# Five sequences in flight instead of four in a two-layer decoder kernel, with one query product, norms on VectorE and no own tile for the maxima

## The chip, the cores and the metric

The kernel runs on one NeuronCore of a Trainium2 chip. The metric is the device time of one execution in microseconds (us). All inputs lie in HBM at the start, and the output is written back to HBM.

## What is computed

64 independent sequences of 128 tokens with 128 channels pass through two decoder layers, in float32. Cut to its stages, each sequence `x` goes through:

```python
# layer 0
x = ln(x + mamba(x))                      # 32 heads: in-projection, causal conv of 4 taps + silu,
                                          # segment sums, decay exp, SSD products, gate, out-projection
x = ln(x + attention(x, ctx, 16 heads))   # ctx: 120 context tokens of the sequence, with a mask
x = ln(x + moe(x))                        # 8 experts (computed for all tokens), top-2 gate
# layer 1
x4 = ln(x + causal_attention(x, 16 heads))
xa = ln(x4 + own_output_product(x4)) * g1 + b1
xb = ln(xa + attention(xa, ctx, 8 heads)) * g2 + b2
x5 = ln(x4 + ln(xb + mlp(xb)) * g3 + b3)
for cell in range(6):                     # a small graph of attention cells, each feeds the next ones
    node[cell + 1] = edge(node[..]) + attention(q, k, v from earlier nodes, 8 heads)
x6 = ln(x5 + ln(node[6]) * gc + bc)
```

One sequence needs 133 items of work in a fixed order, among them nine attentions and eight norms of the plain form `(y - mean) * rstd`.

## The kernel before

The host side lays weights and inputs out; the device program has no Python-side loop over sequences. `chain()` lists the 133 items of one sequence as (kind, what, how far ahead it may overlap). An item has one or more parts, each on one engine (PE is TensorE, DVE is VectorE, ACT is ScalarE, POOL is GpSimd): `engine_times` names the engines and gives them costs, and `schedule` simulates the queues with these costs and returns one fixed order of parts for each engine. That order is written into the program; nothing is chosen at run time. Semaphores carry the dependences.

Four sequences (`SLOTS = 4`) are in flight at once, each at another stage: `SPLIT` gives the item at which each slot's sequence is cut. The program is three bodies: `FILL` starts four sequences, `STEADY` (a hardware loop of 15 trips) finishes the four older ones and starts four newer ones, `DRAIN` finishes the last four. At the end of a body every engine drains, SyncE (SP) clears the semaphores and lets the engines go on (`end_trip`, `end_body`).

PSUM is a ring of seven banks of 512 columns (`RING = 7`) and a bank `acc`. `psum_jobs` says how many banks an item needs; PE claims a bank (`claim`), fills it, and ACT or DVE reads it out (`arrived`, `read_out`). All matmuls are issued by the helper `mm` (L821), so nearly all matmul rows of the profile have that line.

What the change touches:

- An attention (`kind == "qkv"`) needs queries in several copies, in each of which only every second (8 heads) or every fourth head's rows (16 heads) are not zero. Before, the weights themselves are spread by the host (`by_head`) or at the start by DVE (L1467), and each copy is a matmul of its own: four for 16 heads (a bank of their own, job `queries`), two for 8 heads. ACT copies each out of PSUM with its bias (L1245, L1262; L1252 is one instruction of 512 columns).
- A norm (`kind == "norm"`) is one POOL instruction (L1355), behind two small POOL instructions that make `rstd` (L1348, L1350). PE then transposes the result (`turn_x`, L977), which waits for it.
- DVE does the conv taps (L1565), maxima of scores (L1642), attention scaling (L1648, L1649), residuals (L1542) and statistics (L1516, L1517). POOL does the silu products (L1394, L1395, of 512 columns) and the causal mask (L1385).
- `top_T` holds the transposed maxima, in an SBUF tensor of its own. `big` is the working area, 32 tiles of 128x128 for each slot.

## Time and profile before

| what | value |
|---|---|
| three runs | 7104.47, 7106.34 (median), 7122.68 us |
| profiled execution | 7120.76 us, its span 7119.0 us |
| mean granted clock of TensorE | 0.927 of full speed |
| PE busy | 6111.4 us |
| DVE, ACT, POOL busy | 4400.2, 4291.3, 3805.2 us |

The span is from the first to the last recorded instruction; 1.76 us of the execution lie outside it. A trip is counted from SP's first load of `x_in_T` in a body to that in the next. Float32 matmuls stand as two records each in the profile, transposes and bf16 matmuls as one. Matmuls overlap one another, so a group's busy time is the union and less than its count times its mean.

### The profile page before, as it was taken

The page shows a single profiled execution, that of the slowest core. Times are in us where ns is not written, and L with a number is a line of the kernel's source. Part 1 is how long each engine was busy: PE and PEld are TensorE (multiplying, and loading weights), DVE is VectorE, ACT ScalarE, POOL GpSimd, SP SyncE. Part 2 cuts the span into 40 slices and gives each one's busy share as a digit, 9 for nine tenths or more (in the row PEclk, how much of TensorE's full clock was granted, in tenths as well). Part 3 has the DMA queues.
Part 4 walks back from the last instruction along what each step waited for, and adds up shares of the span by engine and source line. Part 5 has one row for each costly group of instructions (what it writes and reads, how often), then busy time and mean ns, then how long its engine had stood idle before and what let it go on. Part 6 is the DMA issues. An engine that isn't in the chain of part 4 may idle for free. (4 is left out here: it accounts for less than half of the span.)

```text
span 7119.0 us, 193365 instructions
## 1 busy us (share of the span) xinstructions
PE 6111.4 (86%) x74851; PEld 4985.6 (70%) x74851; DVE 4400.2 (62%) x15011; ACT 4291.3 (60%) x12545; POOL 3805.2 (53%) x5065
## 2 busy tenths in 40 slices
PE   5888888888888888898888988889888888888887
PEld 4776777767777777677776777767777777777776
DVE  6558476574755747567475664747658476574753
ACT  4457475665756657566574655747566475665754
POOL 4546546364563645646456464654746546364561
PEclk8899999999999999899998999999899999999998
DMA  2000000000000000000000000000000000000000
GB/s 82 2 6 4 5 4 2 7 3 6 4 2 7 3 6 4 5 4 3 6 4 5 5 2 6 4 5 5 2 6 4 5 4 2 7 3 6 4 2 3
DMA packets 57330, 44.71 MB, mean 6 GB/s; under 512 B 30328, under 2 KB 55296, under 8 KB 55680
## 3 DMA queue, kind: packets, MB, share of 16 engines
q1 hardware_dynamic: 56320, 31.22, 1.6%
q8 instruction: 637, 10.44, 0.6%
q14 instruction: 373, 3.06, 0.1%
HBM read 27.00 MB, written 4.19 MB: 4 GB/s over the span
## 5 line engine op out<-in xcount | busy, mean ns | idle before, releaser
L821 PE MATMUL bank<-big 32*128 32x128 f32 (+6 forms) x20006 | 1509.6, 346 | 250.5 <-DVE big L1565 80.7
L1565 DVE SCALAR_TENSOR_TENSOR big<-bank,cols,big 128x127 f32<-128x127 f32 (+2 forms) x6144 | 1618.0, 345 | 52.1 <-ACT big L1187 52.0
L1642 DVE TENSOR_REDUCE top_score<-bank 128x2 f32<-128x256 f32 (+3 forms) x2304 | 939.6, 471 | 912.3 <-PE bank L821 909.4
L821 PEld LDWEIGHTS bank<-big 32*128 32x128 f32 (+3 forms) x20006 | 985.6, 194 | 540.3 <-issue 267.5
L1394 POOL TENSOR_TENSOR tanh_v<-tanh_v,big 128x512 f32<-128x512 f32 x768 | 987.7, 1286 | 559.2 <-ACT tanh_v L1198 444.3
L1395 POOL TENSOR_TENSOR big<-tanh_v,big 128x512 f32<-128x512 f32 x768 | 975.7, 1270 | 60.2
L1348 POOL TENSOR_SCALAR rstd<-mv 128x1 f32<-128x1 f32 x640 | 152.9, 239 | 1559.6 <-DVE mv L1517 1433.0
L1187 ACT ACTIVATE big<-bank,cols 128x128 f32<-128x128 f32 x2048 | 771.3, 468 | 260.6 <-PE bank L821 259.4
L1280 ACT ACTIVATE big<-bank 128x256 f32<-128x256 f32 (+2 forms) x2048 | 674.8, 417 | 349.2 <-PE bank L821 349.0
L821 PE MATMUL bank<-big,cell_w 128*128 128x128 f32 x3840 | 647.1, 304 | 104.9 <-issue 67.5
L821 PE MATMUL bank<-x_in_T,in_w 128*128 128x128 f32 x4608 | 695.5, 298 | 45.3 <-DVE big L1565 15.8
L821 PEld LDWEIGHTS bank<-x_in_T,in_w 128*128 128x128 f32 x4608 | 616.5, 207 | 89.8 <-DVE big L1565 18.6
L821 PEld LDWEIGHTS bank<-big,cell_w 128*128 128x128 f32 x3840 | 533.0, 206 | 186.6 <-issue 89.6
L821 PEld LDWEIGHTS bank<-top_T,shape_c 32*128 32x128 f32 (+1 forms) x11264 | 566.9, 198 | 51.4 <-issue 32.1
L821 PE MATMUL bank<-top_T,shape_c 32*128 32x128 f32 (+1 forms) x11264 | 591.6, 288 | 0.0
L1262 ACT ACTIVATE big<-bank,cell_bias 128x128 f32<-128x128 f32 x1152 | 340.6, 369 | 395.8 <-PE bank L821 392.8
L1385 POOL TENSOR_TENSOR big<-big,shape_c 128x512 f32<-128x512 f32 x256 | 319.4, 1273 | 370.3 <-ACT big L1280 370.3
L1648 DVE RECIPROCAL inv<-bank 128x8 f32<-128x8 f32 (+1 forms) x576 | 122.3, 212 | 631.8 <-PE bank L1075 630.4
L821 PE MATMUL bank<-big,up_w 128*128 128x128 f32 x4096 | 510.2, 278 | 1.3 <-ACT top_T L1268 0.4
L821 PEld LDWEIGHTS bank<-big,up_w 128*128 128x128 f32 x4096 | 480.9, 193 | 15.4 <-DVE big L1676 6.7
L1593 DVE TENSOR_TENSOR ring_l<-bank,ring_l 128x512 f32<-128x512 f32 x512 | 327.9, 686 | 260.4 <-PE bank L821 260.3
L821 PE MATMUL bank<-big,head_values 128*17 128x128 f32 (+2 forms) x11264 | 460.1, 281 | 3.6 <-ACT big L1280 2.1
(177 smaller groups left out, 10946.4 us busy)
## 6 DMA issues: line engine op xcount, KB each, us to landing
x_in_T<-in_x_T SPq DMA_DIRECT2D x64, 64.0 KB, 3.0
big<-in_prep SPq DMA_DIRECT2D x1, 4096.0 KB
x_N<-in_x SPq DMA_DIRECT2D x64, 64.0 KB, 1.9
out_x<-y SPq DMA_DIRECT2D x64, 64.0 KB, 1.6
ctx_T<-in_ctx_T SPq DMA_DIRECT2D x64, 60.0 KB, 2.3
in_w<-in_w_in SPq DMA_DIRECT2D x1, 2320.0 KB
up_w<-in_up SPq DMA_DIRECT2D x1, 2048.0 KB
misc_w<-in_misc SPq DMA_DIRECT2D x1, 1860.0 KB
```

Source lines behind the costliest of these rows:

```text
L821: return pe.matmul(o, lhsT, rhs, start=start, stop=stop, skip_group_check=True)
L1187: ins = act.activation(v[:, t, :], b[:, t * P:(t + 1) * P], ACT.Identity, scale=col("taps", TAPS * ch + TAPS - 1), bias=col("conv_b", ch))
L1262: act.activation(dst[:, 0:n], b[:, i * TOK:i * TOK + n], ACT.Identity, bias=bias)
L1280: ins = act.activation(to, sc, ACT.Exp, scale=what.scale)
L1348: link(pool.tensor_scalar(rstd[:, s, 0:1], mv[:, s, 1:2], 1e-6 if name == "node" else 1e-5, None, ALU.add))
L1385: pool.tensor_tensor(causal_probs(s, h, k), probs(s, h, k), const("tri").unsqueeze(1).to_broadcast([P, k, TOK]), ALU.mult).then_inc(causal ...
L1394: link(pool.tensor_tensor(th, th, u, ALU.mult))
L1395: pool.tensor_tensor(u, th, u, ALU.add).then_inc(silu_done, 1)
L1565: ins = dve.scalar_tensor_tensor(out=v[:, t, back:], in0=b[:, t * P:(t + 1) * P - back], scalar=col("taps", TAPS * ch + TAPS - 1 - back), ...
L1593: read_out(dve.tensor_tensor(m, b[:], m, ALU.mult), ("bc", t, s, odd))
L1642: read_out(dve.tensor_reduce(tops(s, a, j), b, AX, ALU.max), job)
L1648: link(dve.reciprocal(inv[:, s, 0:a.heads], both[:, :, a.dh]))
```

## The change

Seven edits are made together:

1. `SLOTS` is 5. 64 sequences are twelve batches of five and one of four. The bodies are `FILL` (five start), `STEADY` (11 trips), `LAST` (five finish, four start) and `DRAIN` (four finish); the host pads the inputs. `RING` stays 7.
2. The `queries` jobs and the spread weights are gone: one product with the plain query weights goes to the same bank as keys and values, and ACT makes the copies with a column of zeros and ones as its scale.
3. In the 16-head cross attention ACT makes its copies only after DVE has read keys and values from that bank (`keys_read`).
4. The norm is a DVE instruction (`normalise`).
5. `top_T` lies in tile 13 of `big`; `cell_w` is a sixth smaller; the descriptor reserve in SBUF is 1024 bytes. These make room for the fifth slot.
6. `wait_once` leaves out waits that an earlier wait of that engine in the body covers.
7. `SPLIT`, `URGENCY` and several costs in `engine_times` are new, so `schedule` makes other orders.

```diff
-SLOTS = 4
-TRIPS = BATCH // SLOTS
+SLOTS = 5
+TRIPS = -(-BATCH // SLOTS)
+REST = BATCH - (TRIPS - 1) * SLOTS
+PADS = 2
...
-        return {0: (("pe", 0, 1.3), ("act", 0.65, 1.05), ("dve", 0.8, 0.6)),
-                1: (("pe", 0, 1.3), ("act", 1.09, 0.93)), 2: (("pe", 0, 0.86), ("act", 1.09, 1.05))}[what.n]
+        return {0: (("pe", 0, 0.65), ("dve", 0.88, 0.54), ("act", 0.6, 1.3)),
+                1: (("pe", 0, 0.65), ("act", 0.88, 1.8))}.get(what.n, (("pe", 0, 0.65), ("act", 0.88, 1.2)))
...
     if kind == "norm":
-        return ("pool", 0, 0.35),
+        return ("dve", 0, 0.34),
...
-SPLIT = [INDEX[at] for at in (("qkv", CELLS[2]), ("qkv", CELLS[0]), ("qkv", CROSS1), ("qkv", SELF1))]
+SPLIT = [INDEX[at] for at in (("qkv", CELLS[5]), ("lin1", None), ("own_out", None), ("qkv", SELF1), ("gate", None))]
...
-FILL, STEADY, DRAIN = Body(False, True), Body(True, True), Body(True, False)
+ALL, SOME = range(SLOTS), range(REST)
+FILL, STEADY, LAST, DRAIN = Body((), ALL), Body(ALL, ALL), Body(ALL, SOME), Body(SOME, ())
...
-        top_T = sb("top_T", [P, SLOTS, TOK])
...
+        def top_T(s):
+            return tile(s, 13)
...
+            reached = {}
+
+            def wait_once(eng, signal, n):
+
+                if reached.get(signal.num, 0) < n:
+                    eng.wait_ge(signal, n)
+                    reached[signal.num] = n
...
-                        if a.heads == 16:
-                            b = claim(("queries", n, s))
-                            for m in range(4):
-                                ins = mm(b[:, m * TOK:(m + 1) * TOK], wq[m], source)
-                            filled(ins, ("queries", n, s))
-                            b, o = claim((kind, n, s)), 0
-                        else:
-                            b, o = claim((kind, n, s)), 2 * P
-                            for m in range(2):
-                                mm(b[:, m * TOK:(m + 1) * TOK], wq[m], source)
-                        mm(b[:, o:o + a.keys], wk, src_k)
-                        filled(mm(b[0:a.keys, o + P:o + P + DM], src_v, wv), (kind, n, s))
+                            wq, wk, wv = w(f"q{n}"), w(f"k{n}"), w(f"v{n}")
+                        b = claim((kind, n, s))
+                        mm(b[:, 0:TOK], wq, source)
+                        mm(b[:, P:P + a.keys], wk, src_k)
+                        filled(mm(b[0:a.keys, 2 * P:2 * P + DM], src_v, wv), (kind, n, s))
...
+                        if a is CROSS0:
+                            act.wait_ge(keys_read[s], 1)
+                        for m in range(a.per_group):
+                            bias = (0.0 if a is SELF1 else cell_bias[:, m, a.cell:a.cell + 1] if a.cell is not None else
+                                    col(f"bq{a.n}", m))
+                            ins = act.activation(queries_T(s, a)[:, m, :], b[:, 0:TOK], ACT.Identity, bias=bias,
+                                                 scale=const(f"heads{a.heads}")[:, m:m + 1])
...
-                    if kind == "norm":
-                        dst = {"x4": x_4[s], "xa": x_a[s], "x6": y[:, s, :]}.get(what, x_N[:, s, :])
-                        pool.wait_ge(rstd_ready[s], body.stats_count(s, what))
-                        pool.tensor_scalar(dst, y[:, s, :], mv[:, s, 0:1], rstd[:, s, 1:2], ALU.subtract,
-                                           ALU.mult).then_inc(x_norm[s], 1)
...
+                def normalise(name, s, dst):
+                    dve.wait_ge(rstd_ready[s], body.stats_count(s, name))
+                    dve.tensor_scalar(dst, y[:, s, :], mv[:, s, 0:1], rstd[:, s, 1:2], ALU.subtract,
+                                      ALU.mult).then_inc(x_norm[s], 1)
```

The first place is PE's order at the start of the repeated body, where the attention cells of the older sequences stand (`big` is the working area, `cell_w` and `misc_w` are weights, `ctx_T` the context). Before:

```order
375 L821 MATMUL bank<-big,cell_w 128x128 x3
376 L821 MATMUL bank<-cell_w,big 128x128
377 L821 MATMUL bank<-big,cell_w 128x128 x3
378 L821 MATMUL bank<-cell_w,big 128x128
379 L821 MATMUL bank<-big,misc_w 128x128 x2
380 L821 MATMUL bank<-ctx_T,misc_w 128x120
381 L821 MATMUL bank<-misc_w,ctx_T 120x128
382 L821 MATMUL bank<-big 128x128 x8
383 L821 MATMUL bank<-big,misc_w 128x128 x5
384 L821 MATMUL bank<-misc_w,big 128x128
```

Of the change, same place:

```order
461 L834 MATMUL bank<-misc_w,big 128x128
462 L834 MATMUL bank<-big,misc_w 128x128 x2
463 L834 MATMUL bank<-misc_w,big 128x128
464 L834 MATMUL bank<-big,cell_w 128x128 x2
465 L834 MATMUL bank<-cell_w,big 128x128
466 L834 MATMUL bank<-misc_w,big 128x8
467 L834 MATMUL bank<-big,misc_w 128x128 x4
468 L990 MATMUL bank<-shape_c,big 128x128
469 L834 MATMUL bank<-big 128x128 x16
470 L834 MATMUL bank<-big,up_w 128x128 x16
```

A cell's run of three products of `big,cell_w` (two queries and the keys) is one of two, the run of five (four queries, keys) is one of two (row 462), and after the change a fifth sequence's expert products (`up_w`) stand near the start. The whole repeated body has 2540 matmuls before, 635 a sequence, and 3110 after, 622 a sequence.

The second place is where norms stand. Before, on POOL near the end of the repeated body:

```order
246 L1348 TENSOR_SCALAR rstd<-mv 128x1
247 L1350 TENSOR_TENSOR rstd<-rstd,minus_half 128x1
248 L1355 TENSOR_SCALAR big<-y,mv,rstd 128x128
249 L1348 TENSOR_SCALAR rstd<-mv 128x1
250 L1350 TENSOR_TENSOR rstd<-rstd,minus_half 128x1
```

Of the change, on DVE a third into the repeated body:

```order
694 L1504 BN_AGGR mv<-stats 128x2
695 L1508 TENSOR_SCALAR big<-y,mv,rstd 128x128
696 L1557 SCALAR_TENSOR_TENSOR big<-bank,cols,big 128x127 x2
...
704 L1557 SCALAR_TENSOR_TENSOR big<-bank,cols,big 128x125 x2
705 L1508 TENSOR_SCALAR x_N<-y,mv,rstd 128x128
706 L1643 RECIPROCAL inv<-bank 128x8
```

The norm has left POOL's queue for DVE's. One norm stands right behind the statistics that it needs (through POOL's two small instructions), the next one behind 18 conv taps.

## Rows read from the trace of the kernel before

**Rows 1.** The page: span, and busy time, share and instructions of each engine.

```profile
span 7119.0 us, 193365 instructions
PE 6111.4 (86%) x74851; PEld 4985.6 (70%) x74851; DVE 4400.2 (62%) x15011; ACT 4291.3 (60%) x12545; POOL 3805.2 (53%) x5065
```

**Rows 2.** Stretches: length, busy time of PE, PEld, DVE, ACT, POOL, granted clock, DMA.

```profile
0.00:69.20 69.20, 23.09 (x99) 20.80 (x100) 18.36 (x99) 1.28 (x1) 3.92 (x9) 1.00 0.53 210
69.20:401.00 331.80, 259.75 (x2752) 212.25 (x2750) 215.36 (x732) 181.98 (x475) 206.38 (x260) 0.83 0.01 1
...
3015.00:3452.00 437.00, 379.77 (x4672) 310.07 (x4672) 273.57 (x932) 268.10 (x784) 237.59 (x316) 0.93 0.02 4
...
6952.00:7119.00 167.00, 134.59 (x1901) 105.32 (x1893) 62.17 (x200) 85.56 (x305) 30.38 (x56) 0.92 0.01 3
```

**Rows 3.** Timeline of SP: first loads of trips.

```profile
401.71 0.35 SPq L745 DMA_DIRECT2D x_in_T<-in_x_T  x1
...
3015.08 0.33 SPq L745 DMA_DIRECT2D x_in_T<-in_x_T  x1
...
3451.98 0.33 SPq L745 DMA_DIRECT2D x_in_T<-in_x_T  x1
```

**Rows 4.** Timeline at the end of a trip: start, us, engine, instruction.

```profile
3012.03 0.81 POOL L1355 TENSOR_SCALAR x_N<-y,mv,rstd 128x128 f32<-128x128 f32 x1
...
3012.99 0.45 PE L977 MATMUL bank<-shape_c,x_N 128*128 128x128 f32 x1 [1.08 <-POOL x_N L1355]
...
3018.01 1.65 PE L821 MATMUL bank<-big,cell_w 128*128 128x128 f32 x6 [4.58 <-issue]
```

**Rows 5.** PE's waits in one trip, 3011.4 to 3448.3: total us, times, longest.

```profile
PE bank L977 <- POOL x_N L1355: 13.4, 9, 2.6
PE bank L821 <- DVE big L1565: 5.4, 4, 2.3
...
PE bank L821 <- issue: 4.6, 1, 4.6
...
PE bank L977 <- POOL big L1355: 1.7, 2, 1.2
```

**Rows 6.** Groups of matmuls: busy us, mean ns; and one run at full clock.

```profile
L821 PE MATMUL bank<-big,cell_w 128*128 128x128 f32 x3840 | 647.1, 304 | 104.9 <-issue 67.5 <-ACT big L1240 27.7 <-ACT big L1235 5.5
L821 PE MATMUL bank<-big,misc_w 128*128 128x128 f32 x1920 | 300.8, 304 | 19.5 <-ACT top_T L1268 11.0 <-ACT big L1233 5.4 <-PEq L729 1.3
...
71.05 2.48 PE L821 MATMUL bank<-x_in_T,in_w 128*128 128x128 f32 x20
```

**Rows 7.** Norms on POOL and DVE work in SBUF: min/median/max ns, or busy us, mean ns.

```profile
L1355 POOL TENSOR_SCALAR x_N<-y,mv,rstd x320: 795/814/822, 174.3 to 7017.0; 128x128 f32<-128x128 f32 x160
...
L1444 DVE TENSOR_SCALAR cell_w<-cell_w,rows x12: 284/288/289, 40.7 to 42.9; 128x128 f32<-128x128 f32 x12
...
L1655 DVE TENSOR_TENSOR y<-big,x_N x64: 291/294/1362, 299.8 to 6974.6; 128x128 f32<-128x128 f32 x64
...
L1655 DVE TENSOR_TENSOR y<-big,x_N 128x128 f32<-128x128 f32 x64 | 40.2, 629 | 2.2
L1394 POOL TENSOR_TENSOR tanh_v<-tanh_v,big 128x512 f32<-128x512 f32 x768 | 987.7, 1286 | 559.2 <-ACT tanh_v L1198 444.3 <-ACT tanh_v L1302 114.9
```

**Rows 8.** ACT reading PSUM: with a bias column, with bias and scale columns, 512 wide.

```profile
L1262 ACT ACTIVATE big<-bank,cell_bias 128x128 f32<-128x128 f32 x1152 | 340.6, 369 | 395.8 <-PE bank L821 392.8
L1187 ACT ACTIVATE big<-bank,cols 128x128 f32<-128x128 f32 x2048 | 771.3, 468 | 260.6 <-PE bank L821 259.4
L1252 ACT ACTIVATE big<-bank 128x512 f32<-128x512 f32 x64 | 38.3, 599 | 65.1 <-PE bank L821 65.1
```

**Rows 9.** Parts of that trip, columns as in Rows 2, and DVE's longest run in it.

```profile
3229.80:3251.70 21.90, 17.52 (x148) 16.58 (x148) 20.70 (x80) 16.59 (x50) 19.49 (x28) 0.93 0.01 2
3251.70:3273.50 21.80, 18.53 (x216) 13.83 (x215) 13.90 (x48) 10.98 (x30) 14.78 (x12) 0.76 0.00 1
...
3245.72 5.21 DVE L1565 SCALAR_TENSOR_TENSOR big<-bank,cols,big 128x125 f32<-128x125 f32 x20
```

More of the change, by code:

```diff
@@ L210, in engine_times @@
     if kind == "project":
-        return (("pe", 0, 0.25), ("act", 0.5, 0.38)) if what.cell is not None else (("pe", 0, 0.15), *residual)
+        return (("pe", 0, 0.42), ("act", 0.65, 0.36)) if what.cell is not None else (("pe", 0, 0.15), *residual)
     if kind == "causal_p":
@@ L262, in psum_jobs @@
         yield (kind, what, s)
-    elif kind == "qkv" and what.heads == 16:
-        yield ("queries", what.n, s)
-        yield (kind, what.n, s)
     elif kind in ("qkv", "turn_m", "pv", "turn_v", "turn_o", "project"):
@@ L770, in end_body, with steady @@
                     sync.sem_inc(go[name], 1)
-            def steady(i):
-                body = STEADY
+            def steady(body, i):
                 events = []
                 for s in slots:
+                    events.append((body.end["norm", "x6", s], "store", s))
+                    if s not in body.newer:
+                        continue
                     load_x(i + 1, s)
@@ L782, in steady @@
                     events.append((body.end["add_x5", None, s], "residual", s))
-                    events.append((body.end["norm", "x6", s], "store", s))
                 for _, name, s in sorted(events):
@@ L809, in _ @@
             end_body(FILL)
-            with sync.Fori(0, TRIPS - 1) as i:
-                steady(i)
+            with sync.Fori(0, TRIPS - 2) as i:
+                steady(STEADY, i)
                 end_body(STEADY)
-            for s in sorted(slots, key=lambda s: DRAIN.end["norm", "x6", s]):
+            steady(LAST, TRIPS - 2)
+            end_body(LAST)
+            for s in sorted(SOME, key=lambda s: DRAIN.end["norm", "x6", s]):
                 sync.wait_ge(x_norm[s], DRAIN.norm_count(s, "x6"))
-                store(TRIPS - 1, s)
+                store(None, s)
             end_body(DRAIN)
@@ L986, in emit @@
                             wq, wk, wv = (cell_w[:, CELL_W[name], a.cell, :] for name in "qkv")
-                            wq = [cell_w[:, CELL_W["q"] + m, a.cell, :] for m in range(2)]
                         else:
@@ L1143, in _ @@
             emit(FILL)
-            with pe.Fori(0, TRIPS - 1):
+            with pe.Fori(0, TRIPS - 2):
                 emit(STEADY)
+            emit(LAST)
             emit(DRAIN)
@@ L1202, in emit @@
                     here[0] = (kind, what)
-                    if body.older and is_new(here[0], s) and s not in started:
+                    if s in body.older and is_new(here[0], s) and s not in started:
                         act.wait_ge(x_norm[s], body.norm_count(s, "x6"))
@@ L1241, in emit @@
                                                 bias=cell_bias[:, 3, what.cell:what.cell + 1]), (kind, what.n, s))
-                    elif kind == "qkv" and what is CROSS0:
-                        b = arrived(act, ("queries", what.n, s))
-                        for m in range(4):
-                            ins = act.activation(queries_T(s, what)[:, m, :], b[:, m * TOK:(m + 1) * TOK], ACT.Identity,
-                                                 bias=col("bq0", m))
-                        read_out(ins, ("queries", what.n, s))
@@ new lines, in emit @@
+                        if a is CROSS0:
+                            read_out(ins, job)
+                        else:
+                            keys_bias = (0.0 if a is SELF1 else cell_bias[:, 2, a.cell:a.cell + 1] if a.cell is not None else
+                                         col(f"bk{a.n}"))
+                            act.activation(keys_T(s)[:, 0:a.keys], b[:, P:P + a.keys], ACT.Identity, bias=keys_bias)
+                            read_out(act.activation(values(s, a)[0:a.keys, :, 0:a.dh],
+                                                    b[0:a.keys, 2 * P:3 * P].rearrange("p (h c) -> p h c", h=a.heads),
+                                                    ACT.Copy), job)
@@ L1317, in _ @@
             emit(FILL)
-            with act.Fori(0, TRIPS - 1):
+            with act.Fori(0, TRIPS - 2):
                 emit(STEADY)
+            emit(LAST)
             emit(DRAIN)
@@ L1419, in _ @@
             emit(FILL)
-            with pool.Fori(0, TRIPS - 1):
+            with pool.Fori(0, TRIPS - 2):
                 emit(STEADY)
+            emit(LAST)
             emit(DRAIN)
@@ L1622, in emit @@
                         dve.wait_ge(res_loaded[s], 16)
-                        if body.older:
+                        if s in body.older:
                             dve.wait_ge(stored[s], 16)
                         add_residual((kind, s), s, x_N[:, s, :])
+                    elif kind == "norm":
+                        dst = {"x4": x_4[s], "xa": x_a[s], "x6": y[:, s, :]}.get(what, x_N[:, s, :])
+                        normalise(what, s, dst)
                     elif kind == "qkv" and a is CROSS0:
@@ L1729, in _ @@
             emit(FILL)
-            with dve.Fori(0, TRIPS - 1):
+            with dve.Fori(0, TRIPS - 2):
                 emit(STEADY)
+            emit(LAST)
             emit(DRAIN)
```

141 lines of the change are left out of this document (58 added, 83 removed).

## The prediction

> **What bounds the kernel now.** I read the page first. PE is busy 6111.4 of 7119.0 us, DVE 4400.2, ACT 4291.3 and POOL 3805.2 [rows 1]. No engine is full; PE comes nearest, with 1008 us idle, so two things can shorten the span: fewer us of matmuls, and fewer of PE's idle us. Then I cut the span where SP issues the first load of a body. Startup and `FILL` end at 401.7, a trip lasts 3451.98 - 3015.08 = 436.9 us [rows 3], and `DRAIN` takes the last 167. In one trip PE is busy 379.8 us and idle 57.1; per sequence that is 109.2 us: 94.9 busy and 14.3 idle. `FILL` is busy for only 259.8 of 331.8 us [rows 2].
>
> The waits of a trip and the timeline at its end say where the 57.1 us are. PE waits 13.4 + 1.7 = 15.1 us in 11 pieces for a norm on POOL, which is the largest single cause [rows 5]. At the trip's end PE idles 1.08 us for the last norm, then 4.58 us through the change of bodies; with the thin last microseconds before it I count 7 us for each change [rows 4]. The remaining 35 us (8.8 a sequence) are short waits for ACT and DVE, spread over the trip, most of them inside one sequence's chain while the other three have nothing ready. They cluster: about 3240 DVE is busy 20.70 of 21.9 us and POOL 19.49, PE runs dry behind them, and in the next stretch its clock is granted at 0.76, a mean over time at 2.4 and at 1.2 GHz [rows 9]. A steady trip has 0.93, `FILL` 0.83 [rows 2].
>
> **Query products.** Each sequence loses 13 products (3 + 3 in the 16-head attentions, 1 in the other cross attention, 6 in the cells), 832 in all. A product of `big,cell_w` costs 647.1 us / 1920 = 0.337 us of PE's time, one of `big,misc_w` 300.8 / 960 = 0.313 (two records each). So 6 x 0.337 + 7 x 0.313 = 4.2 us a sequence. In a run at full clock it is 2.48 / 10 = 0.248, or 3.2 us, the lower bound [rows 6]. I take 4.2, as these products stand in stretches with other waits: PE busy per sequence becomes 94.9 - 4.2 = 90.7 us, 269 us less in all.
>
> **Masked copies.** ACT now reads with a scale column. Pitch with a bias column is 340.6 / 1152 = 0.296 us, with both 771.3 / 2048 = 0.377 [rows 8]. Eighteen copies a sequence (4 + 2 + 12) get 0.08 us longer, 1.5 us; in the causal attention four of 0.377 replace one of 0.599 us, 0.9 us. ACT gains 2.4 us a sequence, 154 in all, to about 4445 us. It still has over 30% idle, which hides this as work; in the chain of a cell it is 0.16 us later against a product (0.25 to 0.34) that PE no longer makes first. In the cross attention of 16 heads the copies also queue behind DVE's two reads, against three products fewer. I price the chain at nothing; without that cover it is 2.4 us a sequence.
>
> **Norms.** On POOL a norm takes 0.814 us. The trace has no such norm on DVE. The nearest rows: the same operation on the same shape in SBUF took 0.288 us at the start, with POOL idle; an addition of two SBUF tiles, which takes 0.294 us at the median, has a mean of 0.629 and a maximum of 1.362, nearly one POOL instruction (1.286) more [rows 7]. So DVE's work in SBUF sometimes stands still until a POOL instruction ends, and a norm costs between 0.29 and 0.63 us. The hop from POOL's `rstd` to DVE adds about 0.1. On PE's path a norm gets 0.814 - 0.1 - (0.29 to 0.63) = 0.08 to 0.42 us shorter; I take 0.27, times 2.75 waits a sequence = 0.7 us. DVE gets 8 norms a sequence, 2.3 to 5.0 us (147 to 322 in all, I take 200), and goes to about 4600 us; POOL loses 6.5 us a sequence, 417 in all.
>
> The Trainium skill (SBUF — State Buffer, Who interferes with whom) gives the reason that would make the upper bound the rule: a `tensor_scalar` from SBUF to SBUF can run in a two-port mode, VectorE and GpSimd then take turns on one shared port pair, and the second to come stands still for the whole instruction. By it each norm would take 0.63 us and sometimes hold POOL too, the path would gain 0.08 us a norm, and the sum would end 0.19 x 2.75 x 64 = 33 us higher. The slow additions agree; that the start's scaling took 0.288 does not speak against it, as POOL was idle.
>
> **Five in flight.** A change of bodies costs 7 us, shared by five sequences: 1.4 us each instead of 1.75, and there are 13 changes instead of 16. The rest of the idle time is 3.8 - 0.7 = 3.1 us for norms and 8.8 for short waits, 11.9 a sequence. What does a fifth sequence do to it? If nothing, 11.9 stays. If sequences were ready independently, an idle share of 50.1 / 429.9 = 0.117 with four would be 0.117^(5/4) = 0.068 with five, 0.58 of it. I take 0.85, nearer to no help: the seven banks are not more, the stretch where DVE and POOL were both full [rows 9] is not helped by a fifth client, and DVE gets more work. That is 10.1 us. A steady sequence then takes 90.7 + 1.4 + 10.1 = 102.2 us, a trip 511 us.
>
> **The sum.** Startup stays 69 us. `FILL` had 1524 matmuls in its 331.8 us, 0.218 each, and now has 1821 (counted in the order of the built programs); at that rate 396 us, and I take 385 since a fifth sequence overlaps in it. Eleven trips are 11 x 511 = 5621. `LAST` and `DRAIN` have 3777 matmuls; at the trip's 511 / 3110 = 0.1643 us each that is 621, and 10 for the uneven end. 69 + 385 + 5621 + 631 = 6706 us of span. Loads and stores stay on SP's queue and are hidden (the DMA share is 0.02 [rows 2]); the descriptor reserve and `top_T` only make room, priced at nothing. The waits left out by `wait_once` were satisfied already. The profiled execution was 14 us above the median of the runs and 2 above its span, so for the median I say 6700 us, 5.7% less.
>
> **Rivals.**
> *The fifth sequence overlaps freely.* For it: most PE waits are short and inside one chain [rows 5], and with them the low clock after gaps would go [rows 9]. Against it: the clusters. With the factor 0.58 a trip is 5 x (90.7 + 1.4 + 6.9) = 495, and the sum 69 + 370 + 5445 + 611 = 6495 us. I call 6490 to 6600 this case.
> *The fifth adds nothing but its share of the change of bodies.* For it: seven banks for five sequences, and copies that hold a bank longer. With 11.9 us of idle and a product at 0.248, a sequence takes 91.7 + 1.4 + 11.9 = 105.0, a trip 525, the sum 69 + 396 + 5775 + 648 = 6888 us. This case is 6800 to 6900.
> *No change.* If, on top of the case before, claiming banks costs each sequence 4 us more, the 12 bodies with five in flight give back 12 x 5 x 4 = 240 us: 7128. No row shows a bank as the main wait now.
> *Slower: DVE's queue holds the norms.* DVE works in order. A norm stands there behind conv taps (a run of 20 took 5.21 us [rows 9]) or waits for POOL's `rstd`, which itself may be behind two POOL products of 1.29 us; everything queued on DVE behind it waits too, maxima first, and PE for them. The gain of 413 us is used up when each of the 448 transposed norms comes 0.92 us later than now. If half of them wait for half a run, 224 x 2.6 = 582 us, the span is 7290. Against it: DVE is idle for more than a third of a trip.
> *It doesn't do what it says.* The products are certainly gone, by the order; the norms may not be shorter, which is the bound of 0.63 above.
>
> **Chances.** Forecast (6600 to 6800) 0.47; free overlap 0.22; nothing from the fifth 0.22; no change 0.03; slower 0.06. The range of 6520 to 6870 us leaves out about two in ten. A measurement of this kernel can tell about 0.3% from no change. Faster by more than that has 0.92, within it 0.02, slower 0.06.
>
> **What would show it.** PE's matmul records fall by 1664 and its busy time to 5790 to 5900 us. A trip, from SP's loads, is 500 to 521 us. The norm's row on DVE has a minimum near 0.29 and a mean between 0.29 and 0.63. ACT's copies have a mean near 0.47 us. PE's waits for norms fall under 3.1 us a sequence. The granted clock does not fall under 0.92. I am wrong if a trip is under 500 or over 521 us, if DVE waits long for POOL's `rstd`, or if PE waits for banks.

## The result and the profile after

| | before | after |
|---|---|---|
| median of 4 runs, us | 7105.6 (7104.5 to 7122.7) | 6651.4 (6645.8 to 6656.8) |
| profiled execution, us; its span | 7120.8; 7119.0 | 6656.8; 6654.7 |
| ratio to before, 95% interval | 1 | 0.9355 [0.9339, 0.9372] |
| PE busy, idle, us | 6111.4, 1007.6 | 5819.8, 834.9 |
| granted clock, mean | 0.927 | 0.944 |

The change takes 454 us by the medians, 6.4%, or 458 us by the ratio, 6.5%, which the sums below use; 6700 was predicted. The page of the kernel after, beside [rows 1]:

```profile
span 6654.7 us, 185893 instructions
PE 5819.8 (87%) x73187; PEld 4732.7 (71%) x73187; DVE 4637.8 (70%) x15516; ACT 4371.0 (66%) x12737; POOL 3383.4 (51%) x4553
```

DVE took over the 512 norms of POOL (15,516 instructions against 15,011). PE has 1664 records less. ACT's busy time grew by 80 us. The same stretches as in [rows 2], in the same columns: startup, `FILL`, one trip, `LAST`, `DRAIN`:

```profile
0.00:67.20 67.20, 23.14 (x99) 20.77 (x100) 16.32 (x92) 1.28 (x1) 4.25 (x9) 1.00 0.54 213
67.20:439.50 372.30, 299.09 (x3275) 236.46 (x3274) 262.95 (x893) 224.35 (x587) 211.44 (x257) 0.85 0.01 1
2968.80:3473.50 504.70, 451.16 (x5679) 368.91 (x5680) 359.20 (x1196) 338.68 (x986) 262.54 (x351) 0.94 0.02 5
6013.60:6480.00 466.40, 419.13 (x5324) 340.86 (x5325) 315.29 (x1066) 309.53 (x920) 235.97 (x323) 0.96 0.02 4
6480.00:6655.00 175.00, 131.74 (x1682) 99.76 (x1682) 64.27 (x211) 84.00 (x284) 27.45 (x59) 0.86 0.01 3
```

The first load after `FILL` and the one after the eleventh trip, from SP's timeline, as in [rows 3]:

```profile
439.51 0.35 SPq L754 DMA_DIRECT2D x_in_T<-in_x_T  x1
...
6013.64 0.34 SPq L754 DMA_DIRECT2D x_in_T<-in_x_T  x1
```

(6013.64 - 439.51) / 11 gives 506.7 us a trip. In the trip of the window PE is busy 451.2 us and idle 53.5: per sequence 90.2 and 10.7, where it was 94.9 and 14.3. PE's largest waits in a trip of the same length (2965.9 to 3471.0), which answer to [rows 5]:

```profile
PE bank L834 <- DVE top_score L1637: 10.0, 11, 2.9
PE bank L834 <- issue: 4.9, 1, 4.9
...
PE bank L990 <- DVE big L1508: 2.5, 3, 1.2
...
PE bank L990 <- DVE x_N L1508: 1.8, 4, 0.6
```

The norms, which were 15.1 us of a trip's waits, are 4.3. The largest is now `top_score`, the maxima of the attention (L1637). The trip's end, as in [rows 4]:

```profile
2965.94 0.48 PE L990 MATMUL bank<-shape_c,x_N 128*128 128x128 f32 x1 [0.58 <-DVE x_N L1508]
2966.21 1.06 PE L834 MATMUL bank<-big,cell_w 128*128 128x128 f32 x4
2972.18 0.80 PE L834 MATMUL bank<-misc_w,big 128*128 128x128 f32 x2 [4.92 <-issue]
```

The change of bodies still costs PE 4.92 us, now for five sequences. The norm on DVE (L1508) and its neighbours in SBUF, which answer to [rows 7]; first minimum, median and maximum in ns, then busy us, mean ns and the idle time ahead:

```profile
L1508 DVE TENSOR_SCALAR x_N<-y,mv,rstd x320: 315/345/1284, 145.6 to 6553.9; 128x128 f32<-128x128 f32 x160
```

```profile
L1508 DVE TENSOR_SCALAR x_N<-y,mv,rstd 128x128 f32<-128x128 f32 x320 | 155.5, 487 | 52.9 <-POOL rstd L1349 51.8
L1508 DVE TENSOR_SCALAR big<-y,mv,rstd 128x128 f32<-128x128 f32 x128 | 73.2, 572 | 48.3 <-POOL rstd L1349 47.5
L1514 DVE SCALAR_TENSOR_TENSOR x_N<-y,mv,rows 128x128 f32<-128x128 f32 x64 | 38.3, 599 | 2.3
L1508 DVE TENSOR_SCALAR y<-y,mv,rstd 128x128 f32<-128x128 f32 x64 | 32.8, 512 | 3.9 <-POOL rstd L1349 3.9
L1514 DVE SCALAR_TENSOR_TENSOR big<-bank,mv,rows 128x128 f32<-128x128 f32 x64 | 22.5, 351 | 2.3
```

(155.5 + 73.2 + 32.8) us / 512 = 0.51 us a norm. The first row, of 320 norms, has a median of 0.345 and a maximum of 1.284: most are undisturbed, some take about 1 us longer. The two rows of L1514 are the same operation; the one that reads `y` in SBUF takes 599 ns on average and at most 1361, the one that reads a PSUM bank 351 and at most 352. The copies on ACT (answers to [rows 8]), and the products of the cells (to [rows 6]):

```profile
L1253 ACT ACTIVATE big<-bank,cell_bias,shape_c 128x128 f32<-128x128 f32 x768 | 313.9, 469 | 97.0 <-PE bank L834 96.9
```

```profile
L834 PE MATMUL bank<-big,cell_w 128*128 128x128 f32 x3072 | 525.3, 296 | 52.1 <-ACT big L1242 34.5 <-ACT big L1287 15.0 <-DVE top_score L1637 0.6
```

So the total came within 0.7%, and the budget by stages fits: startup 67 against 69, `FILL` 372 against 385, eleven trips 5574 against 5621, the rest 641 against 631. That says where in the program the time went, not which edit took it out.

### The profile page after: what moved, and what is told of

Same layout as the page of the kernel before. It is cut to its first block and busy times, and to the rows that moved or that the text cites. A ratio compares the mean times of both kernels' runs of the same rounds, so it can differ in the third digit from the quotient of the medians.

```text
span 6654.7 us, 185893 instructions
## 1 busy us (share of the span) xinstructions
PE 5819.8 (87%) x73187; PEld 4732.7 (71%) x73187; DVE 4637.8 (70%) x15516; ACT 4371.0 (66%) x12737; POOL 3383.4 (51%) x4553
## 5 line engine op out<-in xcount | busy, mean ns | idle before, releaser
L834 PE MATMUL bank<-big 32*128 32x128 f32 (+7 forms) x20006 | 1524.8, 343 | 313.8 <-DVE top_score L1637 93.0
L834 PEld LDWEIGHTS bank<-big 32*128 32x128 f32 (+3 forms) x20006 | 1003.7, 193 | 619.3 <-issue 285.8
L1637 DVE TENSOR_REDUCE top_score<-bank 128x2 f32<-128x256 f32 (+3 forms) x2304 | 936.7, 470 | 474.6 <-PE bank L834 473.4
L834 PE MATMUL bank<-big,shape_c 32*128 32x128 f32 (+2 forms) x13312 | 673.0, 284 | 15.2 <-ACT head_values L1261 11.9
L834 PEld LDWEIGHTS bank<-big,shape_c 32*128 32x128 f32 (+2 forms) x13312 | 616.2, 176 | 72.2 <-issue 35.7
L834 PE MATMUL bank<-big,cell_w 128*128 128x128 f32 x3072 | 525.3, 296 | 52.1 <-ACT big L1242 34.5
L834 PEld LDWEIGHTS bank<-big,cell_w 128*128 128x128 f32 x3072 | 426.0, 200 | 106.4 <-ACT big L1242 46.0
L834 PE MATMUL bank<-big,head_values 128*17 128x128 f32 (+3 forms) x11264 | 440.5, 281 | 9.9 <-DVE top_score L1637 6.9
L1282 ACT ACTIVATE big<-bank 128x256 f32<-128x256 f32 (+1 forms) x576 | 249.1, 437 | 227.6 <-PE bank L834 225.0
L1349 POOL TENSOR_TENSOR rstd<-rstd,minus_half 128x1 f32<-128x1 f32 x640 | 361.2, 564 | 53.3
L1253 ACT ACTIVATE big<-bank,cell_bias,shape_c 128x128 f32<-128x128 f32 x768 | 313.9, 469 | 97.0 <-PE bank L834 96.9
```

The lines of the kernel that those rows point to most:

```text
L834: return pe.matmul(o, lhsT, rhs, start=start, stop=stop, skip_group_check=True)
L1253: ins = act.activation(queries_T(s, a)[:, m, :], b[:, 0:TOK], ACT.Identity, bias=bias, scale=const(f"heads{a.heads}")[:, m:m + 1])
L1282: read_out(act.activation(mixed_T(s, what), b[:, 0:what.rounds * TOK].rearrange("p (r t) -> p r t", r=what.rounds), ACT.Copy), (kind, what ...
L1349: pool.tensor_tensor(rstd[:, s, 1:2], rstd[:, s, 0:1], minus_half[:], ALU.pow).then_inc(rstd_ready[s], 1)
L1637: read_out(dve.tensor_reduce(tops(s, a, j), b, AX, ALU.max), job)
```

## The experiments

**The question.** The working added three terms: 269 us for the products, 45 for the norms, and 7119 - 6706 - 269 - 45 = 99 for the fifth sequence with its share of the changes of bodies. *Theory one* is that working: each edit pays for itself, whatever the number in flight. *Theory two*: with four in flight PE waits for chains of other engines, so that work taken from PE becomes idle time, and only the fifth sequence makes work count. *Theory three*: the new table of urgencies, which the working did not price, carries much of it. Twelve kernels bear on them. They were timed beside the kernel before; the last columns are from one profiled execution of each, idle is span minus busy. Wherever the number in flight, a cost or an urgency changes, `schedule` makes another order, so such a step holds that order too. Only four kernels keep an order: the query edit alone in before's order, and the repeated products, the waits all written and POOL in halves in that of the changed kernel.

| kernel | ratio to before [95%] | span | PE busy | PE idle | clock |
|---|---|---|---|---|---|
| before | 1 | 7119.0 | 6111.4 | 1007.6 | 0.927 |
| 4 in flight, before's order, query edit alone | 0.9997 [0.9983, 1.0012] | 7112.4 | 5981.6 | 1130.8 | 0.919 |
| 4, query edit alone, planned anew | 1.0382 [1.0358, 1.0406] | 7417.8 | 6152.5 | 1265.3 | 0.898 |
| 4, changed kernel, norms on POOL | 1.0157 [1.0140, 1.0174] | 7225.3 | 6035.7 | 1189.6 | 0.910 |
| 4, changed kernel | 1.0103 [1.0078, 1.0128] | 7155.5 | 6031.7 | 1123.8 | 0.913 |
| 4, changed kernel, old urgencies | 1.0202 [1.0185, 1.0220] | 7225.1 | 6111.5 | 1113.6 | 0.899 |
| 4, changed kernel, urgencies made for four | 0.9788 [0.9768, 0.9807] | 6961.0 | 5977.7 | 983.3 | 0.922 |
| 5, old urgencies | 0.9845 [0.9829, 0.9862] | 6985.7 | 5991.2 | 994.5 | 0.913 |
| 5, products made again, unused | 0.9516 [0.9500, 0.9532] | 6758.8 | 5986.1 | 772.7 | 0.949 |
| 5, norms on POOL | 0.9486 [0.9470, 0.9502] | 6745.0 | 5883.4 | 861.6 | 0.934 |
| **5, the changed kernel** | 0.9355 [0.9339, 0.9372] | 6654.7 | 5819.8 | 834.9 | 0.944 |
| 5, other urgencies, POOL in halves | 0.9296 [0.9280, 0.9311] | 6616.1 | 5833.6 | 782.5 | 0.939 |
| 5, all waits written | 0.9275 [0.9259, 0.9290] | 6600.8 | 5773.9 | 826.9 | 0.951 |
| 5, POOL in halves | 0.9271 [0.9256, 0.9286] | 6594.5 | 5780.3 | 814.2 | 0.952 |

**Four in flight.** The changed kernel with the number in flight and the cuts of before:

```diff
-SLOTS = 5
+SLOTS = 4
-SPLIT = [INDEX[at] for at in (("qkv", CELLS[5]), ("lin1", None), ("own_out", None), ("qkv", SELF1), ("gate", None))]
+SPLIT = [INDEX[at] for at in (("qkv", CELLS[2]), ("qkv", CELLS[0]), ("qkv", CROSS1), ("qkv", SELF1))]
```

> The changed kernel with four sequences in flight and the old four split points; products, masked copies and norms on VectorE as in the changed kernel. Theory A (the fifth sequence fills TensorE's gaps, the norm's move alone gives 0.7 us a sequence): before minus 269 for the products and 45 for the norms, about 6790 us. Theory B (the norm's move removed TensorE's waits for norms, 2.8 us a sequence, and the fifth sequence gives only its share of the change of bodies, about 30 us): 7105 - 269 - 180 = 6655 to 6690 us.

Measured: 7183.5 us, 1.010 of before; both expectations (6790, 6655 to 6690) missed. Without the fifth sequence the other edits, in the order that the change's tables give them, lose 1%. PE has 1664 records less and is busy only 80 us less; it is idle 116 more. The profiled execution is the fastest of four (7157.3 to 7208.7 us), so these two add up to less than the median shows.

**Five in flight, norms on POOL; and four with norms on POOL.** The operation moves back to POOL at the cost that the planner had for it before (the second kernel has the cut above as well):

```diff
-        return ("dve", 0, 0.34),
+        return ("pool", 0, 0.35),
...
+                    if kind == "norm":
+                        dst = {"x4": x_4[s], "xa": x_a[s], "x6": y[:, s, :]}.get(what, x_N[:, s, :])
+                        pool.wait_ge(rstd_ready[s], body.stats_count(s, what))
+                        pool.tensor_scalar(dst, y[:, s, :], mv[:, s, 0:1], rstd[:, s, 1:2], ALU.subtract,
+                                           ALU.mult).then_inc(x_norm[s], 1)
```

> The changed kernel with the norm back on GpSimd, at the cost that the table of before gave it (0.35); five in flight. Theory A: 45 us slower than the changed kernel, about 6700 us, and TensorE's waits for norms stay near 1 to 1.5 us a sequence because other sequences fill them. Theory B: 180 us slower, about 6830 us, with waits for norms near 3.7 us a sequence.

> Four in flight, old split points, the norm on GpSimd at the old cost, and of the large edits only the single query product with masked copies (with the new cost table, urgencies and the waits made once). If the removed products give back their busy time at the granted clock: 7105 - 269 = 6836 us. If they give back only what they take at full clock: 7105 - 206 = 6900 us. If the longer copies on ScalarE take a part of it: above 6900 us.

Measured: 6749.3 us (0.949) at five, between the two expected times, and 7230.0 (1.016) at four, above the 6900 from which on the longer copies were to have a part. The norms' move, with the order that the planner then makes, is worth (0.9486 - 0.9355) x 7105.6 = 93 us at five and (1.0157 - 1.0103) x 7105.6 = 38 at four. How the 93 arise is seen in PE's waits of the two kernels of five; norms on POOL:

```profile
PE bank L990 <- POOL x_N L1354: 70.7, 97, 3.7
...
PE bank L990 <- POOL big L1354: 11.9, 31, 0.8
```

norms on DVE, the changed kernel:

```profile
PE bank L990 <- DVE big L1508: 30.5, 36, 2.2
...
PE bank L990 <- DVE x_N L1508: 24.8, 47, 2.5
```

82.6 us of waits become 55.3, 27 us less. The rest of the step is in PE's busy time, 5883.4 to 5819.8 with the same matmuls: the granted clock rose from 0.934 to 0.944. What raised it, the norms' place or the other order, no kernel separates. Before the change these waits were 235 us, so most of their fall is there with five in flight and the norms still on POOL.

**The old urgencies, at four and at five.**

```diff
-URGENCY = dict(ssd_out=-40, causal_p=40, turn_x=40, conv=-20, lin1=-40, pv=5, conv_silu=-10, experts_down=-40)
+URGENCY = dict(dt=10, gated=-10, scores=20, probs=-10, ssd_out=-5, lin1=-10, experts_down=-20)
```

> As the run with four in flight and norms on VectorE (1.010 of before), but with the urgencies of before. Theory C (the new urgencies were fitted to five sequences and make a bad order for four): it falls to 6900 to 7050 us. Theory D (with four in flight the span is set by the chains of the sequences, and removed products give back little whatever the order): it stays at 7100 to 7200 us.

> The changed kernel with the urgencies of before, five in flight. If the urgencies matter as much as the fifth sequence: over 6800 us. If they are worth only what a list of tie breaks can be, 0.3 to 1%: 6670 to 6720 us.

Measured: 7248.0 us (1.020) at four, slower than either expectation, and 6993.3 (0.985) at five, as expected if the urgencies matter as much as the fifth sequence. The table is worth 1.0% at four and 4.9%, 348 us, at five. It moves instructions and removes none; at five PE is busy 171 us longer without it, at a clock of 0.913 instead of 0.944, and idle 160 longer.

**The products made again.** Each removed product is put back as a repetition of the one that is left, in the same columns of the same bank; the output is that of the changed kernel.

```diff
-                        mm(b[:, 0:TOK], wq, source)
+                        for _ in range(a.per_group):
+                            mm(b[:, 0:TOK], wq, source)
```

> The changed kernel with the 13 removed query products a sequence written again as repeats of the plain one, in the same place and bank, so that TensorE has its old work in the new order (the planner doesn't know of them). My prediction's price: 4.2 us a sequence, 269 us slower, about 6920 us. Full-clock price: 206 us slower. Theory D, under which PE work lies partly in gaps also with five: 100 us or less slower.

Measured: 6762.4 us, 0.952. The 832 products cost (0.9516 - 0.9355) x 7105.6 = 114 us, 1.8 a sequence; 269, 206, or 100 and less had been expected. In the profiled executions the span is 104 us longer: PE is busy 166 us more (0.200 a product), and 62 of them replace idle time (834.9 to 772.7).

**The query edit alone, planned anew, and in the order of before.** Both kernels keep four in flight, norms on POOL, the urgencies and the waits of before. In the first the planner has the new costs and makes another order of it; queries, keys and values also share one bank there, as in the changed kernel, ACT waits for `keys_read`, and the maxima lie in the working area. The second is before with nothing but the query edit, every other instruction in its old place. Its diff:

```diff
-                            for m in range(4):
-                                ins = mm(b[:, m * TOK:(m + 1) * TOK], wq[m], source)
+                            for _ in range(1):
+                                ins = mm(b[:, 0:TOK], wq, source)
...
-                            read_out(act.activation(queries_T(s, a), b[:].rearrange("p (m t) -> p m t", m=4), ACT.Copy),
-                                     ("queries", a.n, s))
+                            for m in range(4):
+                                ins = act.activation(queries_T(s, a)[:, m, :], b[:, 0:TOK], ACT.Identity, bias=0.0,
+                                                     scale=const("heads16")[:, m:m + 1])
+                            read_out(ins, ("queries", a.n, s))
```

> The kernel before with only the query edit: one product, masked copies, the three costs for it, the maxima in the working area; four in flight, norms on GpSimd, all waits, all other costs, urgencies and split points of before. My prediction's price for products: 7105 - 269 = 6836 us. Theory D: 7050 to 7150 us, since the product was not what the chains waited for. Theory E (the masked copies lengthen each attention's chain on ScalarE): slower than before, up to 7230 us as the run with four in flight and norms on GpSimd.

> The kernel before with the single query product and the masked copies, but with the jobs, costs, split points and urgencies of before untouched, so that every engine's order is that of before; only the 13 products a sequence are gone and the copies have their scale column. My prediction's price (269 us for the products, nothing for the copies): 6836 us. Theory D (the removed products lie partly beside other waits, and five in flight gave 114 us for them): 6990 to 7050 us. Theory E (the longer copies in the chains eat it up): 7050 to 7200 us. If it is near 7380 as the query edit with the planner's new order, the work and not the order was the cause there.

Measured: 7381.8 us (1.038) planned anew, slower than all that was expected; 7115.2 (0.9997, of ten runs) in the old order, inside the range of the theory that the longer copies eat the gain up. The page of the latter, and a trip of it in the columns of [rows 2]:

```profile
span 7112.4 us, 190223 instructions
PE 5981.6 (84%) x73187; PEld 4810.7 (68%) x73187; DVE 4396.2 (62%) x15005; ACT 4419.4 (62%) x12737; POOL 3804.5 (53%) x5065
```

```profile
3011.40:3451.40 440.00, 374.86 (x4568) 300.27 (x4568) 272.79 (x932) 276.19 (x796) 237.74 (x316) 0.92 0.02 4
```

PE lost 130 us of work and gained 123 of idle time; ACT has 128 more (154 were predicted). This trip loses 4.9 us of busy time and is no shorter: 440.0 us against 436.9. So at four the products and copies together are worth nothing, where theory one has 269 us. It does not show that the products alone are worth nothing, as the copies grew in the same kernel. One place of a trip shows both at work, from the queries of the 16-head cross attention to its scores. Before:

```profile
3250.51 1.80 PE L821 MATMUL bank<-big,misc_w 128*128 128x128 f32 x8
3252.35 1.14 ACT L1245 ACTIVATE big<-bank,cols 128x128 f32<-128x128 f32 x4
3255.01 0.85 PE L821 MATMUL bank<-big 32*128 32x128 f32 x16 [2.26 <-DVE big L1565]
```

With the query edit alone, in the same order:

```profile
3244.93 0.39 PE L821 MATMUL bank<-big,misc_w 128*128 128x128 f32 x2
3246.52 1.52 ACT L1244 ACTIVATE big<-bank,cols,shape_c 128x128 f32<-128x128 f32 x4
3249.33 1.24 PE L821 MATMUL bank<-big 32*128 32x128 f32 x16 [3.57 <-ACT big L1301]
```

PE's run of query products is 1.41 us shorter, ACT's four copies take 0.38 us longer, and PE waits 3.57 us instead of 2.26: from the first product to the scores it is 4.40 us against 4.50. Summed over PE's waits, those for ACT rose from 246 to 348 us, those for POOL from 236 to 253, and those for DVE fell from 381 to 347. How much of that comes from the longer copies and how much from PE being earlier stays open; theory two fits these numbers but is not proved by them.

The two kernels of this pair are 3.8% apart with equally many matmuls; the order is one of their differences, the shared bank and the waits are others.

**All waits written.** The changed kernel writes a wait only where its value has not been waited for on that signal; this edit writes every one, some 4,200 more instructions.

```diff
-                if reached.get(signal.num, 0) < n:
+                if True:
```

> The changed kernel, but every wait is written again, also those that an earlier wait of the engine covers. My prediction: no difference, 6640 to 6665 us, since the waits are satisfied when they are reached. Rival: each wait costs its queue some time that TensorE cannot hide, 20 to 60 us slower.

Measured: 6601.7 us, 0.928: faster than the changed kernel by 0.9%, where no difference or a slower kernel was expected. The edit leaves the order of work on every engine as it was. PE's largest row of waits for the maxima, 116.2 us with a longest of 2.9 in the changed kernel, is half of that here:

```profile
PE bank L834 <- DVE top_score L1637: 58.2, 129, 1.1
```

One such place in the timelines (start, us, engine; in brackets the idle time ahead). The changed kernel:

```profile
2756.76 1.34 DVE L1521 SCALAR_TENSOR_TENSOR y<-big,rstd,x_N 128x128 f32<-128x128 f32 x1 [0.38 <-POOL rstd L1349]
2758.56 1.39 DVE L1637 TENSOR_REDUCE top_score<-bank 128x2 f32<-128x256 f32 x4
```

```profile
2756.69 1.26 POOL L1388 TENSOR_TENSOR tanh_v<-tanh_v,big 128x512 f32<-128x512 f32 x1
```

```profile
2759.01 1.53 PE L834 MATMUL bank<-big 32*120 32x256 f32 x7 [2.58 <-DVE top_score L1637]
```

With all waits written:

```profile
2741.82 0.34 DVE L1521 SCALAR_TENSOR_TENSOR y<-big,rstd,x_N 128x128 f32<-128x128 f32 x1
2742.24 1.26 POOL L1388 TENSOR_TENSOR tanh_v<-tanh_v,big 128x512 f32<-128x512 f32 x1 [0.48 <-ACT tanh_v L1200]
2742.63 1.39 DVE L1637 TENSOR_REDUCE top_score<-bank 128x2 f32<-128x256 f32 x4
2743.08 1.13 PE L834 MATMUL bank<-big 32*120 32x256 f32 x5 [0.19 <-DVE top_score L1637]
```

In the changed kernel POOL's product of 1.26 us starts 0.07 us ahead of DVE's instruction, which then takes 1.34 us; here POOL waits 0.48 us for ACT, DVE starts 0.42 us ahead of it and takes 0.34. The us is handed on to the statistics and the maxima; PE waits 2.58 us instead of 0.19. By the Trainium skill (SBUF — State Buffer, Who interferes with whom) a VectorE instruction with two inputs in SBUF and a GpSimd instruction that reads SBUF meet on one shared port pair, an exclusive lock, and the order of issue decides who stands still. The trace agrees, with 1.34 against 0.34 us. So a shift of half a us between the engines makes the difference at this place.

It is not shown that such places make the 0.9%. The span is 53.9 us shorter, but only 8.0 of it is in PE's idle time: as its waits for DVE fell from 360 to 305 us in all, those for ACT rose from 352 to 400. The other 45.9 us are in PE's busy time, at a clock of 0.951 instead of 0.944. Why 4,200 more waits end in a higher clock stays open.

**POOL in halves.** If holds of the port do it, shorter holds must help. Each of the two products of a silu on POOL is cut in two; POOL gets 1664 instructions more:

```diff
-                        link(pool.tensor_tensor(th, th, u, ALU.mult))
-                        pool.tensor_tensor(u, th, u, ALU.add).then_inc(silu_done, 1)
+                        cuts = [(h * n // 2, (h + 1) * n // 2) for h in range(2)]
+                        for lo, hi in cuts:
+                            steps[0] += 1
+                            pool.tensor_tensor(th[:, lo:hi], th[:, lo:hi], u[:, lo:hi], ALU.mult).then_inc(pool_step, 1)
+                        for h, (lo, hi) in enumerate(cuts):
+                            pool.wait_ge(pool_step, steps[0] - 1 + h)
+                            ins = pool.tensor_tensor(u[:, lo:hi], th[:, lo:hi], u[:, lo:hi], ALU.add)
+                        ins.then_inc(silu_done, 1)
```

> The changed kernel with each of GpSimd's two silu instructions cut into two halves of columns. Lock theory (a VectorE instruction with SBUF operands on both read sides stands still until a running GpSimd instruction ends): the norm's mean on VectorE falls from 0.51 to 0.40 to 0.45 us and its maximum from 1.33 to about 0.8, while the median stays at 0.345; GpSimd's busy time grows by some 290 us (two of 0.73 for one of 1.27); the whole changes by -40 to +40 us. Rival (the long norms are something of VectorE itself): mean and maximum stay.

Measured: 6599.2 us, 0.927: 52 us less than the changed kernel, a little more than the 40 that were expected at most, and not to be told apart from the kernel above. The halves on POOL and the norms on DVE (here L1514):

```profile
L1391 POOL TENSOR_TENSOR tanh_v<-tanh_v,big 128x256 f32<-128x256 f32 x1536 | 1097.4, 736 | 742.3 <-ACT tanh_v L1200 596.5 <-ACT tanh_v L1300 144.2
```

```profile
L1514 DVE TENSOR_SCALAR x_N<-y,mv,rstd 128x128 f32<-128x128 f32 x320 | 137.0, 429 | 44.8 <-POOL rstd L1349 43.1
L1514 DVE TENSOR_SCALAR big<-y,mv,rstd 128x128 f32<-128x128 f32 x128 | 57.6, 450 | 51.3 <-POOL rstd L1349 50.4
...
L1514 DVE TENSOR_SCALAR y<-y,mv,rstd 128x128 f32<-128x128 f32 x64 | 28.7, 448 | 4.0 <-POOL rstd L1349 4.0
```

A norm now takes 223.3 / 512 = 0.44 us instead of 0.51, DVE is busy 59 us less at the same work, though POOL is busy 218 us more. The mean fell into the expected band and the median stayed (0.340 for `x_N`), as the lock has it. The maximum of `x_N` did not fall to 0.8 but stayed at 1.284; POOL's causal mask, 1.28 us each, was not cut. It isn't proof that the whole 0.8% comes from the lock: PE still waits 105.9 us for the maxima, with a longest of 3.1, so the place above was not what it mended, and any edit of this kind shifts all meetings at once.

**Other urgencies, at four and at five.** A table made for four, and one for five on top of the halves:

```diff
-URGENCY = dict(ssd_out=-40, causal_p=40, turn_x=40, conv=-20, lin1=-40, pv=5, conv_silu=-10, experts_down=-40)
+URGENCY = dict(turn_xs=10, turn_m=20, ssd=-10, probs=10, turn_node=10, experts_up=-5, ssd_out=-40, gates=40, mixer_out=20,
...
```

> The changed kernel with four sequences in flight, as in the run of four with the norms on DVE (7183.5 us, 1.010 of before), but with a table of urgencies made for four instead of the one that the change made for five. It asks how much of the step from 1.010 to 0.936 belongs to the fifth sequence and how much to an order that suits the number in flight. Theory A (the fifth sequence itself brings it: four chains leave PE with nothing ready whatever the order): 1.00 to 1.02 of before, 7110 to 7250 us, with a granted clock of 0.90 to 0.92. Theory B (the order carries most of it): 0.955 to 0.98, 6790 to 6960 us, with PE's busy time at or under 5950 us. Between them, at 0.98 to 1.00, both have a share, and the fifth sequence has the larger one.

> The changed kernel with POOL's two silu instructions cut in halves (which gave 6599.2 us, 0.927 of before) and another table of urgencies for five in flight. If the order still has something to give on top of the shorter holds of the port, 6500 to 6580 us (0.914 to 0.925) with a granted clock of 0.95 or more. Rival: the order of the change is already as good as five chains allow, and another one only moves the meetings of DVE and POOL: 6580 to 6700 us. Against both, an order that reads well and meets badly on the chip, as at four, over 6700 us.

Measured: 6961.3 us (0.979) at four and 6617.9 (0.930) at five. At four the ratio lies at the upper edge of the band that was expected if the order carries most (0.98), and PE's busy time above it (5977.7 us against 5950): order is worth 1.0103 - 0.9788 = 3.2% there. From there to 0.9355 it is 308 us, the step from the one tuned kernel of four to the one of five; whether either table is the best for its number is not known. Its page, and the norm that leads its waits:

```profile
PE 5977.7 (86%) x73187; PEld 4815.0 (69%) x73187; DVE 4585.9 (66%) x15516; ACT 4384.4 (63%) x12737; POOL 3392.9 (49%) x4553
```

```profile
PE bank L990 <- DVE x_N L1508: 129.3, 110, 5.2
```

At five the other table left PE idle 32 us less than the halves alone did (782.5 against 814.2) and is 0.3% slower all the same, at the edge of what the intervals can tell: PE is busy 53 us longer at a clock of 0.939. The time is inside the rival's range; that only the meetings of DVE and POOL moved was not measured.

## Why the prediction was right, and where it was not

**What bounds the kernel** was half right. PE comes nearest to full, and a trip is PE's busy time plus its idle time. That fewer us of matmuls shorten the span by as much is wrong at four in flight: the kernel with 130 us less of them, and longer copies on ACT, ended at the same time.

**Query products** failed. The term was 4.2 us a sequence, 269 in all, with 3.2 as the floor. The runs show 1.8 (114 us) at five and, with the copies, nothing at four. The records are right (1664) but a removed product was taken for a shorter path; in part it only let PE wait sooner, as at the place shown. Even PE's busy time fell by only 0.200 us a product at five and 0.156 (129.8 / 832) at four, under the floor of 0.248. The clock has a share in it: it fell from 0.927 to 0.919 when they were taken away at four, and rose from 0.944 to 0.949 when they were put back at five, which makes the other matmuls longer in the one case and shorter in the other. The table bears this out: PE's busy time times its clock is 5470 to 5525 us in all twelve kernels with 73,187 records, and 5665 and 5681 in the two with 74,851. By these figures a product is worth an estimated 0.20 to 0.23 us at full clock.

**Masked copies** held in size for one copy, 0.469 us; ACT has 128 us more with the query edit alone and 80 more in the changed kernel, where 154 were predicted. That they cost nothing on the path is not borne out: PE's waits for ACT rose by 102 us at four, and with the products the whole cancels there. The price of the copies by themselves was not measured.

**Norms.** The bounds held: 0.51 us lies between 0.29 and 0.63, DVE's idle time for `rstd` ahead of them is 51.8 + 47.5 + 3.9 = 103.2 us in all, and the standing still beside POOL is there. That each norm would take 0.63 was too strong a reading of the lock: only those that meet a POOL instruction stand still. The term, 0.7 us a sequence, was half of the step measured at five with its new order, 93 / 64 = 1.5. PE's waits for norms give only 27 us of it, 0.4 a sequence; the rest came with a higher granted clock, for which the working had no term.

**Five in flight** failed in the other direction. Once the products' 114 and the norms' 93 us are taken off, 458 - 114 - 93 = 251 us are left for the fifth sequence, the order and the small edits, where the working had 99. This takes the steps as if they added up. Among the small edits are the waits left out, which were priced at nothing and cost (0.9355 - 0.9275) x 7105.6 = 57 us. The factor 0.85 on the short waits wasn't far off in the sum of idle time (10.7 us a sequence against 11.5); but the busy time of 90.2, which looked like 94.9 less 4.2 for products, was 2.6 for products (166 / 64) and the rest for the most part a better clock. At four with the same instructions PE was busy 6031.7 us, at five 5819.8.

**The order** had no term. The table of urgencies stood in the diff, and alone is worth 4.9% at five. With it left as it was, the changed kernel would have come to 6993 us, outside the range and past the rival in which the fifth adds nothing.

**The sum** therefore was right by cancellation: 155 us too much for products, 48 too little for norms, 152 too little for the fifth sequence, the order and the rest. That these nearly cancel was luck.

**Rivals.** DVE's queue as a bound did not come: waits for norms fell from 3.7 to 0.9 us a sequence. At four with the table made for four PE waited 129 us for the norms in `x_N`, with a longest of 5.2, so the queue can matter there. Claims of banks can't be told apart from other waits for ACT in the views, so that rival is only bounded: all idle time together fell. PE's waits for the maxima, which the rival of DVE's queue had named, rose a little, from 122 us in two rows to 144.

Left open: the copies by themselves, and how much of the 251 us a fifth sequence would bring under one order, since an order for five cannot run at four, and what sets the granted clock in these kernels. With a table made for each number the two steps are 151 us (all other edits at four, 0.9788) and 308 us (to five).

## What to carry to other kernels

In a kernel whose first engine waits on chains of others, work removed from it can come back as idle time, all the more when the same edit lengthens another engine's part of the chain. Give it a range that starts at nothing, and put it back as a dummy to learn its worth. Price the order as an edit of its own: here one table of numbers moved 1 to 5% with no instruction added or removed. And compare parts, not only the total: a right sum can hold three wrong terms.

## What the chip showed that I had not expected

- A kernel's time also moves through the granted clock. All kernels with 73,187 PE records do the same matmuls but for the order, or nearly; their PE busy time runs from 5773.9 us (clock 0.951) to 6152.5 (0.898). Between norms on POOL and on DVE 64 of 90 us came that way, between the changed kernel and the one with all waits 46 of 54. More idle time mostly went with a lower clock, but not always.
- Least idle isn't fastest: 782.5 us idle at 0.939 came out 0.3% behind 814.2 at 0.952.
- Two instructions that start 0.07 us apart, POOL ahead of DVE, cost DVE 1.00 us and PE 2.4 at that place. A kernel with 4,200 more waits, all of them covered by earlier ones, was 0.9% faster.
- Where one operand comes from PSUM the same DVE operation was not disturbed: at most 352 ns, against a mean of 599 and a maximum of 1361 with both in SBUF.
